# Filler work in a fused attention and FFN kernel: smaller pieces, handed out every five steps instead of every eight

## The diff under test

`A_tile` is cut into `A1_tile` (load, statistics, normalise) and `A2_tile` (transposes), `B_chunk` into `B1_chunk` (projection) and `B2_chunk` (products and norm) for one of q and k. Queue entries have a weight, 0 for A1 and 1 for all others. `pace()` acts every fifth step instead of every eighth and takes entries until their weights reach 1.

```diff
-        def A_tile(b1, tt):
+        def A1_tile(b1, tt):
             vS.wait(SY, stx["xst_r"])
...
             stx["xst_r"] = xn_s
+            stx["a_xn"] = xn_s
+
+        def A2_tile(b1, tt):
+            xn_s = stx["a_xn"]
             for half in range(2):
...
-        def B_chunk(b1, ch):
+        def B1_chunk(b1, ch):
...
             stx["qk_w"] = vS.n
+
+        def B2_chunk(b1, ch, s):
             c0, c1, c2 = (SCR[0:96, i * 512:(i + 1) * 512] for i in range(3))
             c3 = c2
-            for s in range(2):
+            if True:
...
             if b + 1 < nb:
-                q1.extend([(lambda tt=tt, b1=b + 1: A_tile(b1, tt)) for tt in range(NT)])
-                q1.extend([(lambda tt=tt, b1=b + 1: FFN_pass1(b1, tt)) for tt in range(NT)])
-                q2.extend([(lambda ch=ch, b1=b + 1: B_chunk(b1, ch)) for ch in range(4)])
+                for tt in range(NT):
+                    q1.append((0, lambda tt=tt, b1=b + 1: A1_tile(b1, tt)))
+                    q1.append((1, lambda tt=tt, b1=b + 1: A2_tile(b1, tt)))
+                for tt in range(NT):
+                    q1.append((1, lambda tt=tt, b1=b + 1: FFN_pass1(b1, tt)))
+                for ch in range(4):
+                    q2.append((1, lambda ch=ch, b1=b + 1: B1_chunk(b1, ch)))
+                    q2.append((1, lambda ch=ch, b1=b + 1: B2_chunk(b1, ch, 0)))
+                    q2.append((1, lambda ch=ch, b1=b + 1: B2_chunk(b1, ch, 1)))
             state = {"step": 0, "gate": False}
             def pace():
                 state["step"] += 1
-                if state["step"] % 8 == 0:
-                    if q1:
-                        q1.popleft()()
-                    elif state["gate"] and q2:
-                        q2.popleft()()
+                if state["step"] % 5 == 0:
+                    wsum = 0
+                    while wsum < 1:
+                        if q1:
+                            w_, fn = q1.popleft()
+                        elif state["gate"] and q2:
+                            w_, fn = q2.popleft()
+                        else:
+                            break
+                        fn()
+                        wsum += w_
```

More of the change, by code:

```diff
@@ L366, in B_chunk @@
                                                         c3, F7[0:96, 0:512], OP.mult))
-            if ch == 3:
+            if ch == 3 and s == 1:
                 stx["lq_done"] = vS.n
@@ L590, in build @@
         for tt in range(NT):
-            A_tile(0, tt)
+            A1_tile(0, tt)
+            A2_tile(0, tt)
         for ch in range(4):
-            B_chunk(0, ch)
+            B1_chunk(0, ch)
+            B2_chunk(0, ch, 0)
+            B2_chunk(0, ch, 1)
         for g in range(4):
@@ L621, in build @@
                 if b + 1 < nb:
-                    q2.append(lambda g=g, b1=b + 1, snap=tS.n: V_group(b1, g, snap))
+                    q2.append((1, lambda g=g, b1=b + 1, snap=tS.n: V_group(b1, g, snap)))
             if stx.get("pending_div") is not None:
@@ L626, in build @@
             while q1:
-                q1.popleft()()
+                q1.popleft()[1]()
             while q2:
-                q2.popleft()()
+                q2.popleft()[1]()
             burst_outproj(b)
```

## The program it belongs to

```python
xn = layernorm(x)                              # x: 32 x 2048 x 1024, f32
# attention, 16 heads; a head has 6 exterior components for q and k, 64 for v
q1, q2, k1, k2 = (xn @ W.T for W in (W1_q, W2_q, W1_k, W2_k))   # 64 columns each
Lq, Lk = exterior(q1, q2), exterior(k1, k2)    # 6 products a head, divided by their norm
attn = softmax(causal(Lq @ (Lk @ J6.T).T * 6 ** -0.5))
a = (attn @ (xn @ W_v.T + b_v)) @ W_out.T + b_out
# FFN: complex linear, xr and xi are the halves of xn
f = concat(xr @ Wr.T - xi @ Wi.T + br, xr @ Wi.T + xi @ Wr.T + bi)
y = x + a + f
```

## Baseline

| | |
|---|---|
| time, median of 2 | 4935.07 us (4928.75 to 4941.4) |
| profiled execution | 4935.57 us, span 4934.5 us |
| spans of the 8 cores | 4909.4 to 4934.5 us |
| PE matmul busy | 3443.1 us (70%) |
| DVE busy | 1562.3 us (32%) |
| ACT busy | 1480.9 us (30%) |
| mean granted TensorE clock | 0.649 of full speed on core 1, 0.648 to 0.655 over the cores |
| chain that ended last | PE 55%, DVE 18%, DMA 9%, issue 8%, ACT 8% |

### One profiled run, no edit

The page is one execution under the profiler, slowest core; times in us unless marked ns, Lnnn a source line. Parts: engine busy times, 40 slices in busy tenths (PEclk is TensorE's granted clock), DMA queues, the critical chain, the costliest instruction groups (busy, mean ns, idle before and its releaser), DMA issues.

```text
span 4934.5 us, 37630 instructions; the slowest of 8 cores (4909.4 to 4934.5 us)
## 1 busy us (share of the span) xinstructions
PE 3443.1 (70%) x11040; PEld 1070.5 (22%) x11040; DVE 1562.3 (32%) x3089; ACT 1480.9 (30%) x1729; POOL 131.1 (3%) x197
## 2 busy tenths in 40 slices
PE   1136676777766866777766867777766787777776
PEld 0113321222211421122211421122211341111112
DVE  0543444432322334433322324443232222212211
ACT  0000034334322114344322204344432204454440
POOL 3000000000000000000000010000000000000001
PEclk9987855566665875556665885557665675555558
DMA  7200310011100130011100040001100031000004
GB/s 77 48 26 1 103 52 22 24 40 43 56 5 0 18 60 26 22 30 52 51 17 0 1 70 24 22 22 52 52 30 0 1 52 18 0 1 0 0 1 68
DMA packets 78284, 146.27 MB, mean 30 GB/s; under 512 B 39680, under 2 KB 42888, under 8 KB 78096
## 3 DMA queue, kind: packets, MB, share of 16 engines
q0 software_dynamic: 56000, 73.28, 8.0%
q1 hardware_dynamic: 22096, 70.59, 5.3%
HBM read 80.80 MB, written 69.21 MB: 30 GB/s over the span
## 4 chain that ended last, share of the span: by engine, by line
PE 55%; DVE 18%; DMA 9%; issue 8%; ACT 8%; DVEq 1%; POOL 0%; ACTq 0%; SPq 0%; POOLq 0%
PE O L540 17%; PE F L567 9%; PE S L500 8%; DMA y<-ost 7%; PE F L377 5%; PE F L410 4%; DVE cdiv L573 3%; ACT exps L523 3%; DVE oT L581 2%; PE F L417 2%; PE F L291 2%; ACT cdiv L560 2%; ACT cdiv L558 2%; PE F L305 2%; DVE scr L264 1%
## 5 line engine op out<-in xcount | busy, mean ns | idle before, releaser
L523 ACT ACTIVATE exps<-S 128x1024 bf16<-128x1024 f32 (+3 forms) x1280 | 1123.4, 894 | 2316.7 <-PE O L540 1540.2
L540 PE MATMUL O<-exps,vaug 128*65 128x512 bf16 (+3 forms) x2560 | 1094.1, 530 | 433.6 <-DVE oT L581 250.2
L500 PE MATMUL S<-fqp,fkp 6*128 6x512 bf16 x2560 | 713.6, 566 | 27.6 <-ACT exps L523 22.1
L567 PE MATMUL F<-cdiv,ones64f 1*64 1x512 f32 x512 | 441.1, 1009 | 160.8 <-ACT cdiv L560 148.4
L540 PEld LDWEIGHTS O<-exps,vaug 128*65 128x65 bf16 x2560 | 230.2, 139 | 964.1 <-issue 964.1
L573 DVE COPY cdiv<-F 64x512 f32<-64x512 f32 x256 | 164.0, 678 | 721.4 <-PE F L567 720.1
L531 DVE TENSOR_TENSOR exps<-exps,tri 128x256 bf16<-128x256 bf16 x512 | 144.8, 291 | 768.9 <-ACT exps L523 768.0
L291 PE MATMUL F<-idt,xnst 128*128 128x128 f32 x512 | 124.2, 424 | 327.4 <-DVE xnst L282 308.0
L500 PEld LDWEIGHTS S<-fqp,fkp 6*128 6x128 bf16 x2560 | 135.1, 98 | 899.1 <-issue 896.6
L450 PE MATMUL S<-wout,oT 128*128 128x512 bf16 x1024 | 261.2, 417 | 84.1 <-DVE ost L459 80.9
L377 PE MATMUL F<-wv,xnT 128*128 128x256 bf16 x2048 | 264.1, 292 | 3.7 <-DVE cdiv L573 3.1
(11 more groups left out here) (76 smaller groups left out, 2134.4 us busy)
## 6 DMA issues: line engine op xcount, KB each, us to landing
y<-ost POOLq DMA_DIRECT2D x128, 512.0 KB, 5.3
xst<-x SPq DMA_DIRECT2D x64, 512.0 KB, 3.6
xnst<-x SPq DMA_DIRECT2D x64, 512.0 KB, 4.2
wv<-wvT POOLq DMA_DIRECT2D x8, 256.0 KB, 18.5
wout<-woutT POOLq DMA_DIRECT2D x8, 256.0 KB, 19.2
tascr<-qk SPq DMA_DIRECT2D x16, 128.0 KB, 1.7
ost<-bout SPq DMA_DIRECT2D x1, 512.0 KB
ost<-bri SPq DMA_DIRECT2D x1, 512.0 KB
```

The costliest lines, as they stand in the source:

```text
L500: tS.inc(TE.matmul(S_ps[:, ss * 1024 + j * 512: ss * 1024 + j * 512 + 512], fk_pad[32 * m4:32 * m4 + 6, kt * 128:kt * 128 + 128], fq_pad[3 ...
L523: sS.inc(SE.activation(e_out, e_in, AF.Exp))
L540: ins = TE.matmul(O4[:, j * 512 + off:(j + 1) * 512], vaug[:, kt * 1040 + h * 65: kt * 1040 + h * 65 + 65], exp_sb[:, ss * 1024 + j * 512 ...
L567: tS.inc(TE.matmul(Fb[0:64, 0:512], ones64f_sb[:], cdiv[0:1, j * 512:j * 512 + 512], start=True, stop=True))
```

## Expected

It took the in-order PE stream, nearly always busy or waiting at a chain's end, as the bound in the three filler batches. Layernorm +15, FFN +10 and split 0 gave +25 us a batch, +75 us: 5005 us, range 4925 to 5085.

## On the chip

Change in run time: +0.99%.

| | before | after |
|---|---|---|
| time, median | 4932.52 us (10 runs) | 4983.38 us (11 runs) |
| ratio to before | 1 | 1.0099, 95% interval 1.0074 to 1.0125 |
| span of the profiled execution | 4934.5 us | 4981.3 us |
| PE matmul, DVE, ACT busy | 3443.1, 1562.3, 1480.9 us | 3422.2, 1556.6, 1476.2 us |

The change made the kernel 1.0% slower, with the same instructions in another order. The forecast was 5005 us, range 4925 to 5085.

What follows compares the result with a forecast made beforehand.

Steps and rivals of the forecast that it cites:

- The halves of a layernorm tile stay together: In the queue, A1 has weight 0 and A2 follows in the same call, so both are still emitted together.
- Layernorm tiles, +15 us a batch: Attention with layernorm tiles: every fifth step gives 8 to 10 full waits a batch for 6 to 7, +15 us.
- FFN tiles, +10 us a batch: Attention with FFN tiles: fewer high-clock steps and 80 steps without filler at 0.50, from 1.4 to about 2 a tile.
- The 1.4: Price of an FFN tile before: sixteen tiles, 320 us, 22 over bare attention, though a tile occupies PE some 6 us.
- five steps, not eight, in which the high clock can be used: Attention behind each FFN tile: closer spacing leaves fewer steps at high clock; part of the +10 us a batch.
- Chunks in pieces, 0: Split of the q/k chunks: removes no link of the chain, second piece starts after cold attention, so 0.
- The sum: The three filler batches: layernorm +15, FFN +10, split 0, together +25 us a batch and +75 us.
- 80 steps without filler work, at clock 0.50: Attention after the FFN tiles: 80 steps left without filler at low clock, counted within the FFN tiles' +10 us.
- the strongest way to a faster kernel: FFN tiles hold the clock high, 8 us a batch; eight more B pieces hide exp, 8 more: about 4885 us.

## Looking back

### Why the prediction was right, and where steps of it failed

**Main cause.** The change made the kernel 1.0% slower (1.0099, 1.0074 to 1.0125; medians 4932.52 and 4983.38 us) because it puts the layernorm tiles at worse places. PE executes in order, so a tile's transposes hold up attention until DVE has made the normalised tile, some 6.7 us of DVE and ACT work that cannot start before DVE is done with the masks or the divide ahead of it. Placed three steps or more behind those, the chain is mostly hidden; placed right behind them it is not. Measured against the same step of the last batch, which has no filler, a tile costs 2.4 to 3.8 us at a hidden place and 6.3 to 8.4 at an exposed one. Every eighth step met six exposed places for sixteen tiles, five of them at a window's end, where ACT's part of the divide is hidden behind the tile; every fifth meets eight, one of them such, and two half exposed. With the layernorm tiles alone back at every eighth step, the kernel took 1.0016 of the time before (0.9986 to 1.0046). The kernel before with only these tiles moved three steps earlier, same spacing and no splits, took 1.0212 (1.0187 to 1.0237). And the changed kernel with 2.3 us of DVE work left out of each tile lost 2.1 to 2.2 us at each exposed or half exposed place and 0.2 to 0.6 at hidden ones.

**The halves of a layernorm tile stay together: right.** The first half has weight 0, so the second is taken in the same call. The transposes of after still wait for DVE, 51.3 us in the first batch where they waited 41.9.

**Layernorm tiles, +15 us a batch from two to three more full waits: the number right, the working in part.** Measured +15.9 (73.0 to 88.9). There were two more full waits and two half ones, and PE waited 9 us longer. The other 7 us the prediction did not have: a tile at a window's end without a new group of heads behind it saves PE up to 1.9 us of a later wait, and four tiles fewer stand there. That the two come to the forecast is in part luck.

**FFN tiles, +10 us a batch, from 1.4 to 2 us a tile because fewer steps follow each on the high clock: size about right, price and reason wrong.** Measured +7.5 (47.9 to 55.4), so from 3.0 to 3.5 a tile. The 1.4 came from 320 us read as 128 steps with sixteen tiles. They held 120 steps and fifteen tiles; the full 128 steps took 352 us. With these tiles alone back at every eighth step, they cost 47.3 us a batch, and the kernel took 1.0045 of the time before.

The failed step is "five steps, not eight, in which the high clock can be used" as a net cost. The steps lost are real: the sixth to eighth behind a tile saved 3.3 us a batch in that run. But tiles at every fifth step start more often on the high clock that the one before left, and their matmuls take 3.6 us a batch less. The two cancel. Away from window ends a tile costs 3.4 us at either spacing. What differs is that four of sixteen tiles stood at a window's end without a new group of heads behind it, at -0.2 to 1.9 us each, and after the change one does. At such an end, ACT computes logarithm and exp of the divide while the tile's matmuls run, and PE is spared 1.8 us of waiting. With all sixteen at window ends they cost 40.3 us a batch (kernel 1.0023 of the time before). One reason that it was not less: the clock falls in the divide, and each of the sixteen starts on the low one and takes PE 4.8 to 6.1 us, against 3.6 on the high one.

**Chunks in pieces, 0: wrong.** The prediction said that the split removes no link of the chain and its second piece starts after cold attention. The first holds. The second failed at two of the four chunks: there the attention between the pieces ran at the high clock, and the first products of the second piece took 0.64 to 0.67 us instead of 1.17. And the pieces gain. With each chunk whole at the place of its first piece the kernel took 1.0200 of the time before (1.0172 to 1.0229), and the chunks 139.9 us a batch for 125.8. Part of that pays for worse places: at the old ones the whole chunks cost 133.5. So the net is -7.7 for the chunks and +2.3 for the v groups behind them. What was overlooked is whose steps run at the high clock. After the projection's sixteen matmuls a step's two matmuls into O take 0.62 us for 1.06; with the chunk whole, that time goes to a chain that mostly waits. This makes 4.6 us of the 14.1 (5.6, less 1.0 behind the last whole chunk), a place at a window's end 3.4; some 6 stay open.

**The sum.** Forecast 15 + 10 + 0 = 25 us a batch, +75; measured 15.9 + 7.5 - 7.7 + 2.3 = 18 us a batch, +54, of which 49 to 51 appear in the medians and 46.8 in the spans. The term furthest off is that of the q/k and v work, put at 0 and measured at -5.4 us a batch.

**80 steps without filler work, at clock 0.50.** The prediction named them beside the FFN tiles' +10. They cost nothing extra: in after, steps 161 to 240 take the time of the last batch to within 0.3 us. As the strongest way to a faster kernel it named 8 us a batch from the pieces, by hiding exps, and 8 from FFN tiles close together. The pieces gained about that, but the largest part that can be read is the clock and not the exps. The FFN tiles gained nothing in sum, although their stretch shows clock 0.74 for 0.68.

The Trainium skill says, in "Perfetto Trace Analysis", section Optimizing Scalar/DVE Operations, that where Scalar or Vector are not saturated but cause bubbles on other engines, breaking up instructions may let work complete sooner. The trace agrees with the first half: DVE is 31% busy, and its order sets what PE waits for. The split made here was not of that kind, since no DVE instruction got nearer to its data.

### What to carry to other kernels

When filler work is handed out into an in-order stream, its price is set by where it lands in the period of the main loop, not by how evenly it is spread: price each place once, from the same step with and without filler, and put work with a long side chain (here the layernorm) where the side engine has just been idle, and work that is nearly all PE (here the FFN) where PE would wait for another engine. A split can pay only if the parts really land apart; a weight of 0 on the first half undoes it. Dense matmuls leave the clock high for a few steps, so let useful PE work follow them and not a chain of waits.

### What the runs showed of the hardware

- Attention alone never got the high clock, though PE was back to back. In the last batch a step takes 1.53 us, score matmuls 0.61 and O matmuls 1.06 overlapping, in runs of up to sixteen steps, and the granted clock was 0.50 for 743 us; that is the level of 1.2 GHz. Behind the 16 matmuls of an FFN tile (128 rows, 128 columns) or the 16 of a projection it was 1.00, 2.4 GHz, and the same matmuls took 0.39 and 0.62. The attention matmuls use 6 of 128 rows, or 65 of 128 columns. That their size is the reason was not tested.
- What a tile leaves, the next one can use: an FFN tile that found the granted clock high took PE 3.6 us, one that found it low 4.2 to 6.1, and the same two groups of four matmuls 1.02 and 1.03 us instead of 1.91 and 1.91.
- The Trainium skill, "TensorE: Matmul & The Clock Gate", section Why this matters for your kernels, says to keep TensorE busy continuously to get the full clock. By that rule the bare attention should run on the high clock; the trace disagrees, with 0.50 throughout.
- Order alone moved the time by 2.1% (tiles three steps earlier) with identical instructions. Prices of places repeat to 0.2 or 0.3 us between kernels for the layernorm tiles (7.7 at place 5 in each of five kernels with a tile there), and a forecast from them gave 109 us a batch where 109.0 was measured. Those of FFN tiles vary more (0.3 to 2.1 us at the end of a period, where no new group of heads follows), with the clock that the tile finds.
